# A CIN tower on one core: layer 0's last 16 pairs as 96 split rows, low parts over products in a ring of seven, one more group of layer 2 whole

### Which function is being tuned?

```python
e = stack([tbl_f[ids[:, f]] for f in range(32)], axis=1)      # 512 x 32 x 16
x0 = h = e
for i, (W, b) in enumerate(((W0, b0), (W1, b1), (W2, b2))):   # W: 128 x (32 * fields of h)
    z = (x0[:, :, None, :] * h[:, None, :, :]).reshape(B, -1, 16)
    y = relu(einsum('oc,bce->boe', W, z) + b[None, :, None])
    keep, h = (y[:, :64], y[:, 64:]) if i < 2 else (y, y)
    xs.append(keep)
z = sum(concatenate(xs, axis=1), axis=2)                       # 512 x 256
y = relu(relu(concatenate([z, dense_ctx], 1) @ W_top1 + b_top1) @ W_top2 + b_top2) @ W_top3
```

### What does the change do?

Four edits. The block order in DRAM (`BLOCKS`, `STILL`) is another, so that layer 0's four tiles hold all pairs but 16 x 32 of the rows of `REST` (32 partitions); those are split in high and low, laid as 96 rows (high, high, low; the weights as high, low, high), and go in one fp32r matmul. That matmul comes after two groups of layer 2, where the old one ended layer 0 ahead of layer 2. The low part of an S group is written over the group's product, in a ring of seven, so a product's buffer is free only when TensorE has used it. The last group of layer 2 is P where it was S. The scratch of the software DMA descriptors is set to 4096 bytes of a partition.

```diff
-BLOCKS = [0, 1, 1, 0, 1, 0, 0, 1, 0]
+BLOCKS = [0, 0, 0, 1, 1, 1, 1, 0, 0]
-STILL = [0, 39, 0, 40]
+STILL = [0, 51, 12, 44, 20, 64, 108, 59]
+STILL_RUNS = [(0, 2), (2, 4), (4, 7), (7, 8)]
+REST = slice(HALF * 2, HALF * 4)
-KINDS = ["SPSDSSDP", "SPDSPSDS"]
+KINDS = ["SPSDSSDP", "SPDSPSDP"]
-USE = [[1, 0, 3, 2, 4, 7, 5, 6], [1, 2, 0, 3, 4, 6, 5, 7]]
+USE = [[1, 0, 3, 2, 4, 7, 5, 6], [1, 2, 0, 4, 3, 7, 6, 5]]
-        "rough S": 4,
+        "rough S": 7,
-        "parts S": 4,
+        "parts S": 7,
...
+        rest = sb("rest", [3 * F, C], F32R)
+        low_s = nc.alloc_sbuf_tensor_at("low_S", [P, RING["parts S"], GT, C], F32R,
+                                        offset=nc.sbuf_base - 4 * RING["rough S"] * GT * C)
+        w_rest = sb("w_rest", [3 * F, O], F32R)
...
@@ sync: store, load_still
-                for part, first, times in ((slice(0, P), 0, 3), (slice(0, G), 5, 2), (slice(G, P), 2, 1)):
+                for part, first, times in ((slice(0, G), 0, 3), (slice(G, P), 3, 4), (slice(0, G), 7, 2)):
...
-                for q in range(Q):
-                    sp.dma_start(x_still[F * q:F * q + F, :], scratch[c, STILL[q]:STILL[q] + F, :]).then_inc(done, 16)
+                for a, b in STILL_RUNS:
+                    sp.dma_start(x_still[HALF * a:HALF * b, :], still(c, a, b)).then_inc(done, 16)
@@ vector
-                nc.vector.tensor_tensor(x_still[:, :], x_rot[:, k, T0, :], near, ALU.mult).then_inc(s_made0, 1)
+                nc.vector.tensor_tensor(x_still[REST, :], x_rot[REST, k, T0, :], near[REST, :],
+                                        ALU.mult).then_inc(s_made0, 1)
+            def rest_low(c):
+                dve.wait_ge(s_resthigh, 2 * (c + 1))
+                nc.vector.tensor_tensor(rest[2 * F:3 * F, :], x_still[REST, :], rest[REST, :].bitcast(F32),
+                                        ALU.subtract).then_inc(s_restlow, 1)
...
-                if last and kind == "P":
+                if last and kind in "PS":
                     dve.wait_ge(s_used[last[1]], used(*last))
...
                     make(s, k, edge, 1, g)
+                    if g == REST_LOW_AFTER and (edge is None or s + 1 < CHUNKS):   # REST_LOW_AFTER = 1
+                        rest_low(s + 1)
@@ scalar
+            def rest_high(c, first):
+                act.wait_ge(s_made0, NG0 * (c + 1))
+                if not first:
+                    act.wait_ge(s_used[-1], NG0 * c)
+                for part in (REST, slice(0, F)):
+                    nc.scalar.activation(rest[part, :], x_still[REST, :], ACT.Copy).then_inc(s_resthigh, 1)
...
@@ step: after layer 1's roundings
+                if edge is None or s + 1 < CHUNKS:
+                    rest_high(s + 1, False)
@@ tensor
-                pe.wait_ge(s_made0, NG0 * (c + 1))
-                nc.tensor.matmul(y[0][:, :], w0_sb[:, T0, :], x_still[:, :],
-                                 start=False, stop=True).then_inc(s_used[-1], 1)
+            def layer0_rest(c):
+                pe.wait_ge(s_restlow, c + 1)
+                nc.tensor.matmul(y[0][:, :], w_rest[:, :], rest[:, :], start=False, stop=True).then_inc(s_used[-1], 1)
...
-                    layer(s, 1, edge, lambda: mlp3(0), NG // 2 if edge == LAST_STEP else None)
+                    layer(s, k, 1, edge, lambda: layer0_rest(s + 1), REST_WITHIN)   # REST_WITHIN = 2
...
-    nc = bacc.Bacc("TRN2", target_bir_lowering=False, num_devices=1)
+    nc = bacc.Bacc("TRN2", target_bir_lowering=False, num_devices=1, dynamic_dma_scratch_size=4096)
```

More of the change, by code:

```diff
@@ L76 @@
 RING = {"P": 3,
-        "rough S": 4,
+        "rough S": 7,
         "rough D": 1,
-        "parts S": 4,
+        "parts S": 7,
         "parts D": 1}
 assert all(sorted(order) == list(range(NG)) for order in USE)
-assert all(len(TAKEN[buf[-1]]) % n == 0 for buf, n in RING.items())
 EARLY = 3
@@ L88 @@
 assert (STEPS - 8) % SLOTS == 0
+assert RING["rough S"] == RING["parts S"]
 PART = 6
@@ L103, in kind_of, with slot, last_user @@
     return KINDS[layer][g]
[L106 to L113, removed]
+def slot(buf, k, layer, g):
+    return (len(TAKEN[buf[-1]]) * (k % SLOTS) + TAKEN[buf[-1]].index((layer, g))) % RING[buf]
+def last_user(buf, s, k, edge, layer, g):
+    order = TAKEN[buf[-1]]
     n = order.index((layer, g))
     while True:
-        n -= ring
+        n -= 1
         back, (l, j) = -(n // len(order)), order[n % len(order)]
+        if slot(buf, k - back, l, j) != slot(buf, k, layer, g):
+            continue
         if edge is None or 0 <= edge - back - l < CHUNKS:
@@ L167, in dlrm_tower @@
         rough = sb("rough", [P, RING["rough S"], GT, C])
+        low_s = nc.alloc_sbuf_tensor_at("low_S", [P, RING["parts S"], GT, C], F32R,
+                                        offset=nc.sbuf_base - 4 * RING["rough S"] * GT * C)
         high = {kind: sb(f"high_{kind}", [P, RING[f"parts {kind}"], GT, C], F32R) for kind in "SD"}
-        low = {kind: sb(f"low_{kind}", [P, RING[f"parts {kind}"], GT, C], F32R) for kind in "SD"}
+        low = {"S": low_s, "D": sb("low_D", [P, RING["parts D"], GT, C], F32R)}
         w0_sb = sb("w0_sb", [P, T0 + 1, O])
+        w_rest = sb("w_rest", [3 * F, O], F32R)
         wp_sb = sb("wp_sb", [P, len(OF["P"]), GT, O])
@@ L209, in dlrm_tower @@
         s_store = sem("s_store")
+        s_wrest = sem("s_wrest")
+        s_wrestlow = sem("s_wrestlow")
+        s_resthigh = sem("s_resthigh")
+        s_restlow = sem("s_restlow")
         s_start = [sem("s_start0"), sem("s_start1")]
@@ L273, in windows, with still @@
             return bass.AP(v.tensor, v.offset, [[C, P], [1, tiles * C]])
+        def still(c, a, b):
+            apart = STILL[a + 1] - STILL[a] if b > a + 1 else 0
+            assert [STILL[n] for n in range(a, b)] == [STILL[a] + apart * (n - a) for n in range(a, b)]
+            v = scratch[c, STILL[a]:STILL[a] + 1, :]
+            return bass.AP(v.tensor, v.offset, [[apart * C, b - a]] * (b > a + 1) + [[C, HALF], [1, C]])
         def blocks(c, first, apart, times, parts):
@@ L292, in store @@
                 rows = emb[:, k, :, :].rearrange("p (a j) e -> p a (j e)", a=1)
-                for part, first, times in ((slice(0, P), 0, 3), (slice(0, G), 5, 2), (slice(G, P), 2, 1)):
+                for part, first, times in ((slice(0, G), 0, 3), (slice(G, P), 3, 4), (slice(0, G), 7, 2)):
                     n = part.stop - part.start
-                    sp.dma_start(blocks(c, first, 3, times, n),
+                    sp.dma_start(blocks(c, first, 1, times, n),
                                  rows[part, :, :].to_broadcast([n, times, JC * E])).then_inc(s_store, 16)
             def load_still(c, done):
-                for q in range(Q):
-                    sp.dma_start(x_still[F * q:F * q + F, :], scratch[c, STILL[q]:STILL[q] + F, :]).then_inc(done, 16)
+                for a, b in STILL_RUNS:
+                    sp.dma_start(x_still[HALF * a:HALF * b, :], still(c, a, b)).then_inc(done, 16)
             def load(c, k, t0, t1, done):
@@ L384, in look_up, with take_low @@
                     ).then_inc(s_gather[k], 16)
-            def take_low(c, layer, g):
-                at = slot("parts S", layer, g)
+            def take_low(c, k, layer, g):
+                at = slot("parts S", k, layer, g)
                 pool.wait_ge(s_high[layer], high_done(c, layer, g))
-                nc.gpsimd.tensor_tensor(low["S"][:, at, :, :], rough[:, slot("rough S", layer, g), :, :],
+                nc.gpsimd.tensor_tensor(low["S"][:, at, :, :], rough[:, slot("rough S", k, layer, g), :, :],
                                         high["S"][:, at, :, :].bitcast(F32), ALU.subtract).then_inc(s_low["S"][layer], 1)
@@ L404, in step @@
                             pool.wait_ge(s_rows, c + 1)
-                        take_low(s, 0, g)
+                        take_low(s, k, 0, g)
                 if ahead:
@@ L409, in step @@
                     for g in [g for l, g in OF["S"] if l == 1]:
-                        take_low(s - 1, 1, g)
+                        take_low(s - 1, k, 1, g)
             pool.wait_ge(s_ids, 16)
@@ L424, in _ @@
             nc.vector.tensor_tensor(w0_sb[:, :, :], w0_sb[:, :, :], w0t_sb[:, :, :], ALU.add).then_inc(s_w0ready, 1)
+            dve.wait_ge(s_wrest, 1)
+            nc.vector.tensor_tensor(w_rest[REST, :], w0_sb[REST, T0, :], w_rest[REST, :].bitcast(F32),
+                                    ALU.subtract).then_inc(s_wrestlow, 1)
             dve.wait_ge(s_whigh, 1)
@@ L444, in layer0 @@
                         dve.wait_ge(s_start[g], 16 * (1 if g else Q + 1))
-                    last = last_user("P", c - 1, edge, -1, g)
+                    last = last_user("P", c - 1, k - 1, edge, -1, g)
                     if last:
                         dve.wait_ge(s_used[last[1]], used(*last))
-                    nc.vector.tensor_tensor(prod[:, slot("P", -1, g), :, :], x_rot[:, k, GT * g:GT * g + GT, :],
```

(102 more changed lines are left out.)

### Where does the old version spend its time?

One profiled execution on the slowest core, in us unless ns is written; L12 is line 12 of the kernel. 1 busy time (PEld: TensorE's weight loads), 2 busy tenths in 40 slices (PEclk: granted clock), 3 DMA queues, 4 the chain that ended last, 5 costly groups with the idle time before them and its releaser, 6 DMA issues.

```text
span 531.6 us, 5642 instructions
## 1 busy us (share of the span) xinstructions
PE 488.4 (92%) x1674; PEld 311.5 (59%) x1674; DVE 437.2 (82%) x405; ACT 288.3 (54%) x329; POOL 429.3 (81%) x276
## 2 busy tenths in 40 slices
PE   0669769999999999999999999999999999999997
PEld 0225445757575656666575757566665767674656
DVE  0473689898989989898989898998989899984750
ACT  2052348384765657474838466564747384844441
POOL 6888579999898989898999989898989586761660
PEclk9998979999999999999999999999999999999999
DMA  6678707263554627181725446362718161200000
GB/s 217 231 268 315 298 10 280 77 230 132 167 196 142 223 100 262 30 300 35 278 84 191 170 143 219 133 229 79 284 19 299 47 260 76 63 24 1 0 0 1
DMA packets 24056, 81.26 MB, mean 153 GB/s; under 512 B 4931, under 2 KB 16835, under 8 KB 19942
## 3 DMA queue, kind: packets, MB, share of 16 engines
q1 hardware_dynamic: 19942, 79.98, 41.6%
q0 software_dynamic: 4096, 1.06, 2.0%
HBM read 76.30 MB, written 4.72 MB: 152 GB/s over the span
## 4 chain that ended last, share of the span: by engine, by line
POOL 47%; PE 25%; issue 23%; DMA 2%; ACT 1%; DVE 0%; POOLq 0%; SPq 0%; DVEq 0%
POOL low_S L391 26%; POOL emb L381 21%; PE y L699 3%; PE y L709 3%; PE y L711 3%; PE y L710 3%; DMA x_still<-scratch 2%; PE side L671 2%; PE side L699 2%; PE side L709 2%; PE side L711 2%; PE side L710 2%; PE side L772 2%; PE side L739 1%; PE side L737 1%
## 5 line engine op out<-in xcount | busy, mean ns | idle before, releaser
L391 POOL TENSOR_TENSOR low_S<-rough,high_S 128x1024 fp32r<-128x1024 f32 x128 | 302.6, 2392 | 48.1 <-ACT high_S L582 47.8
L381 POOL DMA_INDIRECT emb<-in_tables,rows_sb x128 | 124.2, 970 | 37.0 <-issue 36.0
L582 ACT ACTIVATE high_S<-rough 128x1024 fp32r<-128x1024 f32 x128 | 133.9, 1055 | 35.0 <-DVE rough L469 32.9
L477 DVE TENSOR_TENSOR low_D<-rough_d,high_D 128x1024 fp32r<-128x1024 f32 x64 | 78.2, 1222 | 39.7 <-ACT high_D L582 39.1
L582 ACT ACTIVATE high_D<-rough_d 128x1024 fp32r<-128x1024 f32 x64 | 65.7, 1027 | 34.0 <-PE side L711 26.1
L469 DVE TENSOR_TENSOR rough<-x_rot,side 128x1024 f32<-128x1024 f32 x64 | 77.5, 1211 | 8.1 <-ACT side L551 8.1
L469 DVE TENSOR_TENSOR rough<-x_rot,h 128x1024 f32<-128x1024 f32 x64 | 77.4, 1210 | 1.3 <-ACT h L551 1.3
L709 PE MATMUL y<-high_S,w_high 128*128 128x512 f32 x136 | 56.6, 416 | 13.0 <-POOL low_S L391 13.0
L551 ACT ACTIVATE kept<-side,cb_sb 64x512 f32<-64x512 f32 x31 | 21.2, 683 | 85.5 <-PE side L711 85.1
L709 PE MATMUL side<-high_S,w_high 128*128 128x512 f32 x120 | 59.4, 495 | 7.7 <-POOL low_S L391 7.7
L699 PE MATMUL y<-prod,wp_sb 128*128 128x512 f32 x136 | 64.2, 594 | 0.5 <-DVE prod L469 0.5
(11 more groups left out here) (66 smaller groups left out, 682.8 us busy)
## 6 DMA issues: line engine op xcount, KB each, us to landing
x_rot<-scratch SPq DMA_DIRECT2D x15, 2560.0 KB, 9.4
x_rot<-scratch SPq DMA_DIRECT2D x15, 1536.0 KB, 6.3
x_still<-scratch SPq DMA_DIRECT2D x64, 64.0 KB, 3.6
scratch<-emb SPq DMA_DIRECT2D x16, 192.0 KB, 8.8
emb<-in_tables,rows_sb POOLq DMA_INDIRECT x128, 2.6
x_rot<-scratch SPq DMA_DIRECT2D x1, 2048.0 KB, 11.2
x_rot<-in_w_split SPq DMA_DIRECT2D x1, 1536.0 KB, 8.9
x_rot<-scratch SPq DMA_DIRECT2D x2, 768.0 KB, 5.4
```

The source lines that it names most:

```text
L381: nc.gpsimd.indirect_dma_start(out=emb[:, k, j, :], out_offset=None, in_=tables, in_offset=bass.IndirectOffsetOnAxis(ap=rows_sb[:, k, j:j ...
L391: nc.gpsimd.tensor_tensor(low["S"][:, at, :, :], rough[:, slot("rough S", layer, g), :, :], high["S"][:, at, :, :].bitcast(F32), ALU.subtr ...
L477: nc.vector.tensor_tensor(low["D"][:, at, :, :], rough_d[:, :, :], high["D"][:, at, :, :].bitcast(F32), ALU.subtract).then_inc(s_low["D"][ ...
L582: nc.scalar.activation(high[kind][:, slot(f"parts {kind}", layer, g), :, :], src, ACT.Copy).then_inc(s_high[layer], 1)
```

### How long did it take before?

| | before |
|---|---|
| median of 3 runs | 534.33 us (533.82 to 535.05) |
| profiled execution: its own time / span | 533.41 us / 531.6 us |
| TensorE (PE) busy | 488.4 us, 92% |
| VectorE (DVE) busy | 437.2 us, 82% |
| GpSimd (POOL) busy | 429.3 us, 81% |
| ScalarE (ACT) busy | 288.3 us, 54% |
| chain that ended last, by engine | POOL 47%, PE 25%, issue 23% |
| DVE `low_D`, 64 times | 1.22 us each, 39.7 us idle before them, for ACT `high_D` |

### What happened to the run time?

The edit cost 3.2% of the run time.

The changed kernel takes 551.95 us (median of 4, 550.41 to 553.15) beside 534.69 us for the kernel before (median of 4): a ratio of 1.032, 95% interval 1.030 to 1.035. The profiled execution took 553.15 us, its span is 551.3 us: 19.7 us more than before.

| us | 1st | 2nd | 3rd | 16th | end | a step, 3rd to 16th |
|---|---|---|---|---|---|---|
| before | 28.67 | 51.97 | 82.47 | 456.72 | 531.6 | 28.79 |
| after | 35.32 | 61.10 | 92.76 | 475.23 | 551.3 | 29.42 |
| lost so far | 6.7 | 9.1 | 10.3 | 18.5 | 19.7 | 0.63 |

A forecast was written before the change was run, and what follows sets the result against it. GpSimd set the pace at 28.92 us a step; after the change TensorE would, at 27.2 us. The terms summed as 534.3 - 15.6 - 0.9 + 1.5 = 519.3, stated as 520 us, range 513 to 529.

The forecast's parts named there:

- 15.6 us of gain forecast: Steady part, the 13 steps that still look rows up: together they save about 15.6 us, at 1.2 us a step.
- GpSimd sets the pace, and a low part less takes it off: Steady step: GpSimd idles only for issue; one of eight low parts less takes it from 28.92 to 26.55 us.
- TensorE then needs 27.2 us a step: Steady step: 14 whole tiles, 22 split ones and a single pass of about 0.23 us sum to 27.2 us.
- Of the 1.7 us that TensorE leaves, a step takes 1.2: Steady step: at most 1.7 us shorter; 1.2 taken, given VectorE's added subtraction, its wait for ScalarE and layer 0's later end.
- The last three steps, without look-ups and bound by TensorE, save 0.3 us each: The last three steps, bound by TensorE: perhaps 0.3 us saved each, 0.9 us in the sum.
- The split rows add 1.5 us at the start: At the start: rounding and subtracting the split rows before the first `h` adds about 1.5 us once.
- The other side, a late hand-over that holds VectorE: 29.7 us a step and 546 us: Steady steps: VectorE held 2.5 us beyond TensorE's 27.2, 0.8 more than now over 15 steps; slower had chance 0.10.

### Why was the prediction wrong?

The change was forecast at 520 us, with a range of 513 to 529; it took 551.95 us. The main cause of the measured outcome is where the split rows' matmul was put. Behind two groups of layer 2 it made ScalarE late in handing on layer 0's result as the new `h` (the hand-over). Behind that, ScalarE was late in rounding the product of a D group, for which VectorE then stood idle 1.38 us in every steady step. With 28.02 us of work of its own in a step, VectorE could not make that up. With that matmul one group earlier, and nothing else changed, the kernel took 535.05 us. With layer 0's old tile, block order and loads put back, and the other edits kept, it took 526.84 us.

The forecast was a gain of 15 us, and the profiled execution lost 19.7 us. Of these 35 us about 24 us lie in the 13 steps from the third to the 16th hand-over (15.6 us of gain forecast, 8.2 us of loss measured), 9 us at the start (1.5 us of loss forecast, 10.3 measured) and 2 us behind them.

- *GpSimd sets the pace, and a low part less takes it off.* Right. GpSimd waits for ScalarE in every steady step after (1.83 us in one place), and with layer 0 put back the step fell from 28.79 to 28.08 us with TensorE busy 60.00 us of 60. That half of the change was worth 8 to 9 us on its own.
- *TensorE then needs 27.2 us a step.* Nearly. With layer 0 put back it needs the 28.08 us; so an estimate for it with the split rows is 28.08 - 0.86 + 0.23 = 27.45 us. No steady step with split rows got down to that.
- *Of the 1.7 us that TensorE leaves, a step takes 1.2.* This is the step that failed. The prediction knew of the small subtraction and of the later hand-over, but took 0.5 us off for both together and did not follow the engines' orders. Steps became 0.63 us longer on average. VectorE's own work, the step less its one long wait, went from 28.92 - 1.95 = 26.97 us to 29.40 - 1.38 = 28.02 us: 0.72 us from the start of the split rows' subtraction to the next operation, the rest in gaps of about 0.1 us. That alone leaves 0.9 us to the old step of 28.92 us. On top comes the wait of 1.38 us, which makes the 29.40 us of every steady step. With the matmul one group earlier that wait was gone, and a step took 28.18 us, of which VectorE waited 0.11 us. VectorE had little room from the start: in the steady part before it was busy 55.97 us of 60, and its 82% of the span was an average over stages with less work.
- *The last three steps, without look-ups and bound by TensorE, save 0.3 us each.* Wrong for the same reason: the step to the 16th hand-over, went from 27.65 to 29.47 us.
- *The split rows add 1.5 us at the start.* The size agrees by luck, and the loads were left out. From the first product to the first hand-over it is 1.6 us more; but there TensorE ran at a granted clock of 0.50 after 4.57 us of idling and came to the split rows' matmul 0.9 us after their subtraction had ended. With eight plain loads, at a granted clock of 1.00, TensorE waited 0.92 us for the subtraction. What the prediction left out cost more: the first product came 5.1 us later, since `x_still` came in loads of several runs of 16 rows. With the eight plain loads it came 4.1 us earlier again, and the kernel took 547.84 us. In step 0 the split rows' matmul also stands behind three more groups of layer 1. At the third hand-over the loss was 10.3 us.
- *The other side, a late hand-over that holds VectorE: 29.7 us a step and 546 us.* In its mechanism that is what happened, at 29.40 us a step. The sum was another: a wait of 1.38 us on VectorE's own 28.02 us, where the prediction put 2.5 us on TensorE's 27.2 us. The start brought the rest. A slower kernel was given a chance of 0.10.

Could the split rows have paid at all? Not in the orders that were tried; other places for the subtraction were not. With the matmul one group earlier, eight plain loads and the split rows' matmul moved ahead in step 0, the kernel took 532.67 us and a step 28.21 us, against 28.08 us without split rows. By the estimates above they give TensorE 0.63 us back and take 1.05 us of VectorE (26.97 to 28.02 us), which then has the longest order.

The loads' lateness fits a rule of the Trainium skill, DMA: Bandwidth & Descriptors, section "Why a DMA increments its semaphore by 16 and not by 1": a DMA is spread over the largest number of engines, at most 16, that divides the size of the slowest dimension on both sides. By it a load of 2 or 3 runs goes to 2 or 3 engines, and one of 16 plain rows to 16. The run with plain loads agrees (first product 4.1 us earlier); no view here shows the engines one by one, so that this is the reason is not shown.

One part stays open. In the profiled execution after, the last layers of the dense net ran at a granted clock of 0.59 (540 to 552 us), where it was 0.96 (520 to 532 us) before. The same 16 matmuls, before and after:

```profile
526.91 2.00 PE L772 MATMUL side<-x_rot 128*128 128x64 f32 x16 [0.47 <-ACT x_rot L658]
```

```profile
544.77 3.67 PE L826 MATMUL side<-x_rot 128*128 128x64 f32 x16 [0.47 <-ACT x_rot L710]
```

From the first small matmul of that stage to the end it is 12.7 us where it was 9.9. The kernel with layer 0 put back also took 3.67 us for them, and the other three variants 2.00, so it does not go with the lateness of `h`. It may differ between executions of one kernel: those of the changed kernel took 553.15 and 552.62 us at a mean granted clock of 0.973, and 551.28 and 550.41 us at 0.980 and 0.979. Its cause stays open.

### What carries over to other kernels?

Taking work off the engine that sets the pace is worth at most the distance to the next engine's own work, waits taken out, in the steady step; count the order of every engine that is near it, instruction by instruction, with what the change adds to it. A value that passes through several engines with fixed orders must be placed where none of them stands waiting for it, since everything behind it in that order is late too: here one group's difference was worth 17 us. And when a load is merged from several runs, look at when it lands: here that cost 4.1 us at the first product.

### What did the runs show of the hardware?

An operation over 32 partitions cost as much as one over 128. VectorE's product of layer 0's last tile took 0.68 us with 128 partitions before and 0.68 us with 32 after, and ScalarE's copy of 32 x 512 took 630 ns where one of 128 x 512 took 602. The change left VectorE's product at full price and added a subtraction at full price. An estimate by the Trainium skill, VectorE: DVE Perf Modes, section "The TRN2 errata — SBUF-src ops pay a fixed extra latency per instruction", whose formula for an fp32 add of two tensors has the elements of one partition and no count of partitions, is (512 + 151) / 0.96 = 691 ns; the rows agree within 2%.

The operations on 32 partitions also lost VectorE some overlap. Like operations on 128 partitions start 1.13 us apart though each takes 1.22 us or more (269.42 and 270.55 in the changed kernel). The subtraction on 32 partitions started only when the one before had ended (262.32, after 261.08 + 1.22), and the next only when the subtraction had (263.04, after 262.32 + 0.68).

The loads of `x_still` took 715 ns to issue in the changed kernel, the median of 64 of which three in four have two or three runs of 16 rows; loads of 32 plain rows took 338 ns and of 16 plain rows 316. TensorE's granted clock in the changed kernel was 1.00 up to 26 us; the engine stood idle for 4.57 us, up to 29.10 us, for the late first product, and the clock was 0.50, the lower of its two levels (1.2 GHz), from 28 to 32 us: the eight matmuls of layer 0 then took 5.94 us where they took 3.70 before.
